# Order of loads at the start, and order of evictions, squares and stores at the change of phases

**Profiler page.** The page is one execution under the profiler, slowest core; times in us unless marked ns, Lnnn a source line. Parts: engine busy times, 40 slices in busy tenths (PEclk is TensorE's granted clock), DMA queues, the critical chain, the costliest instruction groups (busy, mean ns, idle before and its releaser), DMA issues.

```text
span 835.6 us, 13364 instructions; the slowest of 8 cores (827.5 to 835.6 us)
## 1 busy us (share of the span) xinstructions
PE 750.1 (90%) x4224; PEld 358.0 (43%) x4224; DVE 631.9 (76%) x921; ACT 605.4 (72%) x760; POOL 216.6 (26%) x423
## 2 busy tenths in 40 slices
PE   5577799999999999996995996499999999999994
PEld 4333344544444454542542452244454444544442
DVE  5603999999899998996689455779697979795624
ACT  5435788988998979889675854868777778765444
POOL 3100101000010101200000207138474757572503
PEclk8879999999999999998997998599999999999998
DMA  7993100508050230612696550545353525311112
GB/s 165 239 173 55 74 29 5 197 2 279 24 202 2 63 140 9 256 39 83 117 146 208 141 193 21 202 134 170 127 177 110 193 102 187 116 52 51 49 53 102
DMA packets 31494, 97.90 MB, mean 117 GB/s; under 512 B 2496, under 2 KB 6592, under 8 KB 31424
## 3 DMA queue, kind: packets, MB, share of 16 engines
q1 hardware_dynamic: 23088, 84.46, 29.0%
q0 software_dynamic: 8336, 12.58, 10.2%
HBM read 76.06 MB, written 33.55 MB: 131 GB/s over the span
## 4 chain that ended last, share of the span: by engine, by line
PE 64%; DVE 12%; issue 9%; DMA 6%; ACT 5%; POOL 3%; DVEq 0%; POOLq 0%; ACTq 0%; SPq 0%
PE PS L478 32%; PE PS L448 18%; PE PS L576 10%; DMA w_b<-wi 5%; PE PS L470 3%; DVE gb L998 3%; ACT junk L629 2%; DVE dq L967 2%; DVE bnst L935 1%; PE PS L460 1%; DVE r L954 1%; PE PS L487 1%; POOL tmp L306 1%; DVE tb L990 1%; DMA xin<-x 1%
## 5 line engine op out<-in xcount | busy, mean ns | idle before, releaser
L448 PE MATMUL PS<-xc,w_a 128*128 128x512 bf16 x512 | 119.3, 395 | 20.3 <-ACT ob L694 8.5
L448 PE MATMUL PS<-xc,w_b 128*128 128x512 bf16 x512 | 114.3, 385 | 5.0 <-DMA w_b<-wi 5.0
L576 PE MATMUL PS<-xc,w_a 128*128 128x512 bf16 x512 | 111.8, 379 | 0.9 <-DVE xc L1049 0.9
L478 PE MATMUL PS<-w_c,hb 128*128 128x512 bf16 x512 | 111.9, 379 | 0.0
L448 PEld LDWEIGHTS PS<-xc,w_a 128*128 128x128 bf16 x512 | 51.3, 101 | 87.4 <-issue 32.5
L959 DVE TENSOR_TENSOR_SCAN ub<-r,ub,cap 128x512 f32<-128x512 bf16 x64 | 82.2, 1284 | 7.2 <-DVE r L954 1.2
L317 POOL TENSOR_SCALAR tmp<-mv 128x2 f32<-128x2 f32 x16 | 6.6, 415 | 292.4 <-DVE mv L938 292.4
L998 DVE TENSOR_TENSOR_SCAN gb<-gb,hcar,tb 128x512 f32<-128x512 f32 x64 | 77.0, 1266 | 3.2 <-DVE tb L990 3.2
L448 PEld LDWEIGHTS PS<-xc,w_b 128*128 128x128 bf16 x512 | 50.4, 99 | 65.5 <-issue 8.4
L576 PEld LDWEIGHTS PS<-xc,w_a 128*128 128x128 bf16 x512 | 50.0, 98 | 61.5 <-issue 1.4
L478 PEld LDWEIGHTS PS<-w_c,hb 128*128 128x128 bf16 x512 | 49.6, 98 | 61.5 <-issue 2.5
(11 more groups left out here) (126 smaller groups left out, 1307.9 us busy)
## 6 DMA issues: line engine op xcount, KB each, us to landing
xin<-x SPq DMA_DIRECT2D x44, 512.0 KB, 6.0
qt<-y SPq DMA_DIRECT2D x32, 512.0 KB, 4.6
y<-ob SPq DMA_DIRECT2D x31, 512.0 KB, 3.2
y<-ob SPq DMA_DIRECT2D x7, 2048.0 KB, 10.4
ub<-x SPq DMA_DIRECT2D x12, 512.0 KB, 6.2
gb<-x SPq DMA_DIRECT2D x8, 512.0 KB, 4.8
w_a<-wr POOLq DMA_DIRECT2D x2, 1024.0 KB, 24.5
w_b<-wi POOLq DMA_DIRECT2D x2, 1024.0 KB, 36.3
```

The lines of the kernel that those rows point to most:

```text
L448: mm = pe.matmul(bank(m), wsb[name][:, k, m * 128:(m + 1) * 128], xc[:, k, :], start=(k == 0), stop=(k == KC - 1))
L478: mm = pe.matmul(bank(j), act[:, k, s * 128:(s + 1) * 128], rhs(k)[:, half * 512:(half + 1) * 512], start=(k == 0), stop=(k == KC - 1))
L576: mm = pe.matmul(bank(m), wsb["fk"][:, k, m * 128:(m + 1) * 128], xk[:, k, :], start=(k == 0), stop=(k == KC - 1))
```

**Timings so far.**

- time, median of 3 runs: 836.9 us
- the profiled execution: time, span of its slowest core: 837.22 us, 835.6 us
- spans of the 8 cores: 827.5 to 835.6 us
- granted TensorE clock, mean of the core shown: 0.953
- busy: PE, DVE (VectorE), ACT (ScalarE), POOL (GpSimd): 750.1, 631.9, 605.4, 216.6 us
- chain that ended last: PE, DVE, issue, DMA, ACT, POOL: 64%, 12%, 9%, 6%, 5%, 3%
- DMA queues, 0 to 64 us: hardware (x, norm weights): 6.86 MB, 36.7% of the 16 engines' time
- DMA queues, 0 to 64 us: software (weights, cast to bf16): 5.37 MB written, 60.7% of it

**Computes.**

```python
def _L0_attn_ref(x, conv_weight, conv_bias, Wr_w, Wr_b, Wi_w, Wi_b, log_a, out_w, norm_w):
    x_conv = _causal_depthwise_conv(x, conv_weight, conv_bias)      # 4 taps
    r_t = sigmoid(x_conv @ Wr_w.T + Wr_b)
    i_t = sigmoid(x_conv @ Wi_w.T + Wi_b)
    a_t = power(sigmoid(log_a), 8.0 * r_t)
    b_t = sqrt(clip(1.0 - a_t * a_t, 1e-06, None)) * (i_t * x_conv)
    h = _parallel_scan(a_t, b_t)                                    # two cumulative sums over the tokens
    return _rmsnorm(h @ out_w.T, norm_w)

def _L0_ffn_ref(x, W_r, W_k, W_v, mu_r, mu_k):
    xr = mu_r * x + (1.0 - mu_r) * x_prev
    xk = mu_k * x + (1.0 - mu_k) * x_prev
    return sigmoid(xr @ W_r.T) * (square(relu(xk @ W_k.T)) @ W_v.T)

x = x + _layernorm(_L0_attn_ref(_layernorm(x)))
x = x + _layernorm(_L0_ffn_ref(_layernorm(x)))
```

**Modification.** At the start, the loads of chunk 2's x and of the norm weights, and the load of `ow`, wait until the second half of `wi` has landed. In chunk 6 of phase one ScalarE does the first eviction of o ahead of the exponentials, both exponentials ahead of the square roots, and two squares of x2 between evictions of xc. VectorE does both products u of the last chunk ahead of its scans, and those ahead of `mul_q` of chunk 1. ScalarE's list in chunk 0 of phase two is reordered, o of the last chunk is stored and its buffer refilled tile by tile, and chunk 2's `mul_q`, `square_q`, `q_scale` and `add_x2` stand earlier in the lists of VectorE, ScalarE and GpSimd.

```diff
--- before.py
+++ after.py
@@ -38,6 +38,7 @@
     "vecs", "nwl",
     "lx0", "lx1", "lx2", "lx3",
     "sto",
+    "stl0", "stl1", "stl2", "stl3",
     "lQ0", "lQ1", "lQ2", "lQ3",
     "sty0", "sty1", "sty2", "sty3",
     "w_wr0", "w_wr1", "w_wi0", "w_wi1", "w_ow", "w_fr", "w_fk", "w_fva", "w_fvb",
@@ -228,14 +229,16 @@
 
             def store_o(c):
                 on.wait_ge("oe", SUB * (c + 1))
-                src = ob[:, :, :] if c < LAST else gbt
-                sp.dma_start(rows(y_h, c), src).then_inc(S["sto"], 16)
+                sp.dma_start(rows(y_h, c), ob[:, :, :]).then_inc(S["sto"], 16)
 
             def load_q(c):
                 for s in range(SUB):
                     if c >= 1:
                         on.wait_ge("x2", SUB * (c - 1) + s + 1)
-                    on.wait_ge("sto", 16 * (c + 1))
+                    if c < LAST:
+                        on.wait_ge("sto", 16 * (c + 1))
+                    else:
+                        on.wait_ge("stl%d" % s, 16)
                     sp.dma_start(qt[s][:, :], rows(y_h, c, s)).then_inc(S["lQ%d" % s], 16)
 
             def load_X(c, s):
@@ -247,12 +250,13 @@
             for s in range(SUB):
                 on.wait_ge("ln1", s + 1)
                 load_x(1, s)
-            sp.dma_start(nw[:, :], bass.AP(normw_h, 0, [[0, 128], [1, D]])).then_inc(S["nwl"], 16)
             for c in range(NCH):
                 if c == 0:
+                    on.wait_ge("w_wi1", 16)
                     for s in range(SUB):
                         on.wait_ge("ln1", SUB + s + 1)
                         load_x(2, s)
+                    sp.dma_start(nw[:, :], bass.AP(normw_h, 0, [[0, 128], [1, D]])).then_inc(S["nwl"], 16)
                 if c + 3 < NCH:
                     for s in range(SUB):
                         on.wait_ge("ln1", SUB * (c + 2) + s + 1)
@@ -271,9 +275,11 @@
             for s in range(SUB):
                 load_X(1, s)
             load_q(2)
-            store_o(LAST)
-            on.wait_ge("sto", 16 * NCH)
             for s in range(SUB):
+                on.wait_ge("oe", SUB * LAST + s + 1)
+                sp.dma_start(rows(y_h, LAST, s), gbt[:, s, :]).then_inc(S["stl%d" % s], 16)
+            for s in range(SUB):
+                on.wait_ge("stl%d" % s, 16)
                 load_X(2, s)
             load_q(3)
             for c in range(1, NCH + 1):
@@ -400,7 +406,7 @@
                 if c + 1 < NCH:
                     halo(c + 1)
                 if c == 0:
-                    on.wait_ge("ln1", 2 * SUB)
+                    on.wait_ge("w_wi1", 16)
                     weight("ow", "w_ow")
                 if c + 2 < NCH:
                     ln1_rstd(c + 2, 0)
@@ -421,17 +427,13 @@
                     weight_fv(fvb, 4, "w_fvb")
             ln3_rstd(1)
             for c in range(NCH):
-                if c >= 2:
+                if c >= 1:
                     ln4_rstd(c - 1, tiles(c - 1)[2])
                     ln4_rstd(c - 1, tiles(c - 1)[3])
-                if c == 0:
-                    for s in tiles(0):
-                        ln4_rstd(0, s)
                 if c + 2 < NCH:
                     q_scale(c + 2)
-                if c >= 1:
-                    ln4_rstd(c, tiles(c)[0])
-                    ln4_rstd(c, tiles(c)[1])
+                ln4_rstd(c, tiles(c)[0])
+                ln4_rstd(c, tiles(c)[1])
                 if c + 2 < NCH:
                     ln3_rstd(c + 2)
             ln4_rstd(LAST, 2)
@@ -805,7 +807,10 @@
                     square_x2(0, 0)
                     square_x2(0, 1)
                 if c < LAST:
-                    for m in order(c + 1):
+                    for i, m in enumerate(order(c + 1)):
+                        if i == 4 and c == LAST - 1:
+                            square_x2(0, 2)
+                            square_x2(0, 3)
                         evict_xc(c + 1, m)
                 first, second = side(c, 0), side(c, 1)
                 to = [j // 2 for j in order(c - 1)[::2]]
@@ -815,17 +820,15 @@
                     sqrt(0, 0)
                     sqrt(0, 1)
                 elif c == LAST - 1:
+                    evict_o(c - 1, to[0])
                     exp_s(c, first)
                     exp_g(c, first)
-                    sqrt(c, first)
-                    square_x2(0, 2)
-                    square_x2(0, 3)
-                    evict_o(c - 1, to[0])
                     exp_s(c, second)
                     exp_g(c, second)
+                    evict_o(c - 1, to[1])
+                    sqrt(c, first)
+                    evict_o(c - 1, to[2])
                     sqrt(c, second)
-                    evict_o(c - 1, to[1])
-                    evict_o(c - 1, to[2])
                     evict_o(c - 1, to[3])
                 elif c < LAST:
                     exp_s(c, first)
@@ -858,30 +861,29 @@
                 if c == 0:
                     for h in range(4):
                         relu(0, h)
-                    for s in range(SUB):
-                        square_q(1, s)
                     sig_f(0, 0)
                     cast_h(LAST, side(LAST, 0))
                     sig_f(0, 1)
+                    sig_f(0, 2)
                     cast_h(LAST, side(LAST, 1))
+                    sig_f(0, 3)
+                    for s in range(SUB):
+                        square_q(1, s)
                     for s in range(SUB):
                         square_x2(1, s)
-                    sig_f(0, 2)
-                    sig_f(0, 3)
                     for s in range(SUB):
                         evict_o(LAST, s)
+                        square_o(2, s)
                     for s in range(SUB):
                         evict_t3(1, s)
                     for s in range(SUB):
-                        square_o(2, s)
+                        square_q(2, s)
                     for s in tiles(0):
                         square_v(0, s)
+                    for s in range(SUB):
+                        square_x2(2, s)
                     norm4(0, tiles(0)[0])
                     norm4(0, tiles(0)[1])
-                    for s in range(SUB):
-                        square_q(2, s)
-                    for s in range(SUB):
-                        square_x2(2, s)
                     continue
                 else:
                     if c + 2 < NCH:
@@ -1162,12 +1164,12 @@
                         ln1_norm(c + 2, s)
             mix_r(0)
             halo_f(0)
+            for i in range(2):
+                mul_u(LAST, side(LAST, i))
+            for m in order(LAST):
+                scan_h(LAST, m)
             for s in range(SUB):
                 mul_q(1, s)
-            for i in range(2):
-                mul_u(LAST, side(LAST, i))
-                for m in order(LAST)[4 * i:4 * i + 4]:
-                    scan_h(LAST, m)
 
             for c in range(NCH):
                 if c == 0:
@@ -1177,16 +1179,16 @@
                         square_k(0, hf)
                     for s in range(SUB):
                         norm3(1, s)
+                    for s in range(SUB):
+                        mul_q(2, s)
                     shift_diff(1)
                     mix_k(1)
                     for j in groups(0):
                         evict_v(0, j)
+                    for s in range(SUB):
+                        add_x2(2, s)
                     mix_r(1)
                     halo_f(1)
-                    for s in range(SUB):
-                        mul_q(2, s)
-                    for s in range(SUB):
-                        add_x2(2, s)
                     continue
                 else:
                     ty = tiles(c - 1)
```

**Predicted.** TensorE, busy for nine tenths of the span, was taken to bound the kernel, which loses time where it stands still. The terms 8 + 7 + 5 + 15 = 35 us led to 802 us, range 792 to 818.

**Effect.** Run time went down by 4.1%.

The changed kernel takes 802.65 us (median) against 836.83 us; the ratio is 0.9593, with a 95% interval of 0.9574 to 0.9612, so 34.1 us or 4.1% are gone (the ratio applied to 836.83 us; the medians differ by 34.2). In some runs one die has a lower granted clock and the time is longer (915.97 us in one run here), and the medians are of all runs, while the ratios, and the gains worked out from them, leave such runs out. The profiled execution took 801.67 us and its slowest core, core 4, has a span of 800.1 us (all cores 793.0 to 800.1 us), at a mean granted clock of 0.973 against 0.953.

The account below looks back on a forecast made before the run.

Parts of the forecast that it names:

- The start: Kernel start: TensorE's waits of 7.5 us for wr and 5.0 for wi shrink; at most 12.5 us, taken as 8.
- Chunk 6: Chunk 6: nearly all of the 7.4 us that chunk 7's gates wait for evictions of o goes; 7 us.
- The change of phases: Between phases: TensorE's waits of 9.3 us for the relu and 17.7 us for chunk 2's n3 shrink; 5 and 15 us.
- the rival that it would: Start's loads alone: a later wait takes the early gain back, under 4 us left, over 833 us; no chance given.
- The 17.7 us wait for chunk 2's n3: At the change of phases: q_scale first on GpSimd cuts TensorE's wait to 2 or 3 us, taken as 15 us.
- The wait of 9.3 us for the relu, "net 5": At the change of phases: the relu wait nearly vanishes, but chunk 1's n3 comes some 4 us late; net 5 us.
- the way to end slower: Last chunk's evictions of o hold TensorE's banks and gb's refill, late x stalls chunk 0; about 842 us; slower: 0.01.

**Why the prediction was right, and which of its terms were off.**

The time was foreseen as 802 us in a range of 792 to 818, and 802.65 was measured. The forecast added up 8 us at the start, 7 in chunk 6 (the last chunk but one of the recurrence) and 5 + 15 at the change of phases. TensorE is the engine that the time follows, it stood still in three places, the change takes most of those waits away, and what is won in one place reaches the end. The main cause of the 34.1 us is this: orders on the other engines no longer make TensorE wait. The three places were run by themselves: the loads at the start alone gave 11.1 us (827.16 us), ScalarE's list in chunk 6 alone 9.8 us (828.13 us), and the rest of the change, at the change of phases, 13.8 us (824.47 us). The sum, 34.7 us, is the whole. No later wait took an early gain back; the rival that it would is refuted. The exact hit is partly luck, since the terms were off by +3.1, +2.8 and -6.2 us and cancelled. What the two low terms left out is in part the same thing: a wait of TensorE also makes products after it slower.

- **The start** was put at 8 us, at most 12.5, by the two waits for wr and wi. It gave 11.1. TensorE now begins the first product with wi at 47.9 us instead of 58.5 (on the slowest cores of the two kernels). Of these 10.7 us 8.9 are wait, 12.5 us less the 3.6 that are left for wi; the rest is that the 64 products with wr take 13.8 us in place of 15.9, now that no wait stands between their halves, less a start 0.4 us later. Before, the weights shared the DMA engines with the norm weights, issued at 20.8 us, chunk 2's x, from 28.8 to 37.0 us, and ow, at 37.1 us; now all three are issued at 48 to 51 us, once wi has landed. The argument that wr's second half would be only partly helped was too cautious, its 7.5 us wait is gone altogether. The Trainium skill ("DMA: Bandwidth & Descriptors", "Issuing engines are not separate DMA queues") says that transfers started by different engines end up on the same 16 DMA engines and interleave. The traces agree: with the start's loads alone moved out of the way TensorE starts with wi at 48.6 us instead of 58.5. How much is due to ow and how much to x was not separated.
- **Chunk 6** was put at 7 us, the length of the waits. It gave 9.8. The term left out what a wait does to TensorE's clock. With two waits of 3.5 and 3.9 us among them the 64 products of the gate r had 17.3 us of busy time at a mean granted clock of 0.84 over the stretch; without the waits they took 14.1 us at 1.00. That makes 10.9 us, of which 1.3 come back as a longer wait for xk. The Trainium skill ("TensorE: Matmul & The Clock Gate", "What's actually happening") states two levels of the clock, 1.2 and 2.4 GHz, and that the lower one follows an idle stretch. The profile of the kernel before shows this after each of these waits (granted clock 0.50 from 382.4 to 384.0 and from 391.5 to 393.5 us); not every wait brings it, for in the run of the change of phases alone a wait of the same 3.9 us was followed by 48 products in 10.5 us at 1.00, where the kernel before took 12.2.
- **The change of phases** was put at 20 us, in two terms, and gave 13.8. The 17.7 us wait for chunk 2's n3 was read rightly: `q_scale` of chunk 2 stood on GpSimd behind four `ln4_rstd` that it doesn't need (they ran from 500.1 to 517.9 us and `q_scale` from 518.0 to 521.4; the prediction's 503.7 to 521.2 leaves out the first and takes in `q_scale`). With GpSimd's order alone put back, the kernel took 813.99 us, 11.3 us more by the medians (9.7 by the ratios), and the wait was 14.4 us instead of 3.2. In the traces of the two kernels TensorE gains 16.0 us there, where 15 had been forecast. The 3.2 us that are left are by the trace what the prediction named, the two `ln4_rstd` that still stand ahead of `ln3_rstd`: the squares of x2 were done at 490.4 us, `ln3_rstd` began at 494.0, and the two had taken 11.7 us since 482.4 (3.0 us each beside an idle VectorE, in the run with GpSimd's order put back).
- **The wait of 9.3 us for the relu, "net 5"**, is the term that failed. It said that the first wait nearly vanishes and that a later n3 of chunk 1 takes some 4 us back. Up to the transposes of chunk 1's n3 it is nearly right: 10.9 us won (9.0 of wait and 1.9 of slow products after it) and 6.4 lost leave 4.5. But it stopped there. Between those transposes and fk of chunk 1 another 6.1 us are lost, by three things in TensorE's timeline: the evictions of the last chunk's o, now alternating with the squares of chunk 2's o (`square_o`), which wait for their load, make it wait 0.6 and 0.8 us; after the new 6.2 us wait the granted clock is lower again (0.76 from 466 to 474 us), and the transposes and the first half of fv take longer (8.7 us where 7.1 were needed); and fk waits 0.9 us for the evictions of v. So by the traces this term gave -1.6 us, not 5. The prediction had named the evictions of o only as the way to end slower, at about 842 us, a time that it worked out from no row; what they cost TensorE here is these 1.4 us.
- The two sides of that term are not tied to each other. The prediction gave the right reason for the later n3 (the squares behind the sigmoids) but netted it against the order of u, which has no part in it. With VectorE's order of u and scans put back in the changed kernel it took 813.51 us, 10.9 us more, and chunk 1's n3 was waited for just as long, 6.2 us, though VectorE had done `mul_q` by 425.4 us: the squares of it began on ScalarE at 451.8, right after the last sigmoid of fr. So in the whole change the order of u is worth nearly 11 us, and undoing it does not shorten the new wait, which the traces put down to the squares' place on ScalarE. How much another place would give is open: in the changed kernel VectorE ends the last `mul_q` at 439.7 us, so squares taken tile by tile would have been done at about 440.7 instead of 446.1, by an estimate from these rows 5.4 us earlier at most.
- **Storing o by tiles** was in no term of the sum. Rightly: with it taken back the time is 802.08 us.

GpSimd's part (11.3 us) and that of u (10.9 us), each taken back in the whole change, make 22.2 us (20.4 by the ratios), more than the 13.8 us that this stretch gave alone. Something there must cost time, and the traces show it: from the last chunk's product with ow to fk of chunk 1 TensorE loses 12.5 us of its lead (30.7 to 18.2 us). The two numbers needn't agree closely, since a part taken back also changes what the others wait for. That the squares' place on ScalarE is the source of the 6.2 us is read from the traces; it is not shown by a run, since a kernel with these squares elsewhere was not tried.

GpSimd's timeline in the changed kernel behind the 3.2 us, from the first step of the two `ln4_rstd` to the first of `ln3_rstd`:

```profile
482.39 0.19 POOL L312 TENSOR_TENSOR tmp<-va 128x1 f32<-128x1 f32 x1
...
493.85 0.19 POOL L317 TENSOR_TENSOR nb<-tmp,kmq 128x1 f32<-128x1 f32 x1
494.03 1.14 POOL L323 TENSOR_SCALAR tmp<-sx 128x4 f32<-128x4 f32 x1
```

The steps behind the 6.2 us wait there, from the timelines of ScalarE, VectorE and PE:

```profile
441.00 1.02 ACT L750 ACTIVATE ob<-PS 128x1024 f32<-128x1024 f32 x1 [0.63 <-PE PS L480]
441.92 1.05 ACT L631 ACTIVATE junk<-qt 128x1024 bf16<-128x1024 f32 x1
```

```profile
438.43 1.22 DVE L1012 SCALAR_TENSOR_TENSOR qt<-qt,nw 128x1024 f32<-128x1024 f32 x1
...
449.92 1.29 DVE L1021 SCALAR_TENSOR_TENSOR ub<-qt,kk,ub 128x1024 f32<-128x1024 f32 x1 [10.27 <-POOL kmq L317]
...
459.98 2.98 DVE L1035 TENSOR_SCALAR ln<-ub,rs,nb 128x1024 bf16<-128x1024 f32 x4 [2.87 <-POOL nb L317]
```

```profile
460.94 1.87 PE L472 MATMUL PS<-ident,ln 128*128 128x128 bf16 x16 [6.22 <-DVE ln L1035]
...
466.07 8.74 PE L489 MATMUL PS<-diag,dq 128*128 128x512 bf16 x31 [0.77 <-ACT gb L696]
```

VectorE has done the last `mul_q` by 439.7 us, ScalarE begins its squares at 441.9, after the last sigmoid; then come `q_scale` on GpSimd (kmq at 449.8), `add_x2` on VectorE from 449.9, the squares of x2, `ln3_rstd` and, from 460.0, n3. TensorE was ready at 454.7.

**What to carry to other kernels.**

Line up the same stage in the timelines of two kernels and take the differences: it shows where time is won, where it is given back, and that a stage far from the end still counts if nothing between has slack. Where the metric is the slowest core, look at all cores for the place where they part; here it was the wait for the first weights. When an engine with short lists stands idle (GpSimd had 23 us), look at what its next entry waits for and whether a later entry was ready: an in-order list can hold a long chain of dependent steps behind work that nobody needs yet. Price a wait of TensorE of several us as a range, with and without slow products after it: 7.4 us of wait were 10.9 us here, and one wait of 3.9 us cost 1.7 us more in one kernel and nothing more in another.

**What the runs showed of the hardware.**

A step of GpSimd is not of constant length. In the kernel before, the second of the four `ln4_rstd` ran from 503.67 to 512.1 us, 8.4 us for eight instructions, while VectorE mixed in bf16 and then multiplied q by the norm weights, both in SBUF. One of its steps, 0.19 us at other times, was as long as VectorE's instruction beside it:

```profile
504.65 2.26 POOL L306 TENSOR_TENSOR tmp<-tmp 128x1 f32<-128x1 f32 x1
504.56 2.30 DVE L1049 TENSOR_TENSOR hb<-hb,ln1F 128x4096 bf16<-128x4096 bf16 x1
```

In the run with GpSimd's order put back, where VectorE evicted v from PSUM until 486.7 us and then stood idle, all four took from 484.45 to 496.37 us, 3.0 us each. The Trainium skill ("GPSIMD Engine Reference", "Key points") says that GpSimd shares its SBUF interfaces with VectorE and contends with its two-port modes and with instructions of two SBUF inputs; the two traces agree. So the same four `ln4_rstd` behind which `q_scale` stood took 12 us in one kernel and, from 500.1 us to the start of `q_scale` at about 518, 18 us in the other.

Two table loads of ScalarE, 1.28 us each in the timeline, went with the exponentials in a row (ScalarE has 758 instructions instead of 760), and little beyond these 1.28 us stood between the activations on their two sides: in the kernel before the exponential ended at 374.37 us, the load ran from 374.45 to 375.73, and the square root began at 375.75.
